# Adding layer 0's causal mask on GpSimd instead of TensorE, with a new instruction order

## The edit

The second product of each score unit is gone. GpSimd adds the mask (`causal_f`, 0 or -1e30) into the last 128 columns of the pair's `corr`, in place, behind `spread`; VectorE's add of `corr` now waits for that. The first two pairs of a batch are spread and masked at score steps 0 and 1, each later pair is masked at the even turn step two pairs ahead. All four main order strings are new; the orders named LAST and TAIL are unchanged.

```diff
@@ GpSimd
-                                   ALU.mult).then_inc(corr_ready, 1)
+                                   ALU.mult).then_inc(corr_made, 1)
+
+            def bar(b, p):
+                pool.wait_ge(corr_made, units(b, PAIRS, p + 1))
+                diag = corr[:, p % 2, :, 1:WG, :].rearrange("p h w r -> p h (w r)")
+                pool.tensor_tensor(diag, diag, causal_f.unsqueeze(1).broadcast_to([P, 2, P]), ALU.add).then_inc(corr_ready, 1)
@@ GpSimd, step_a
-                if kind == "score" and i < 2:
-                    spread(b, i)
+                if kind == "score" and i == 0:
+                    spread(b, 0)
+                    spread(b, 1)
+                if kind == "score" and i == 1:
+                    bar(b, 0)
+                    bar(b, 1)
                 if kind == "turn" and i % 2:
                     window(b, i // 2)
+                if kind == "turn" and i % 2 == 0 and i // 2 + 2 < PAIRS:
+                    bar(b, i // 2 + 2)
@@ TensorE, scores
-                          start=True, stop=False)
-                pe.matmul(scores_at(u)[:, n - P:n], ident_b[:], causal[:], start=False, stop=True).then_inc(score_mm, 1)
+                          start=True, stop=True).then_inc(score_mm, 1)
@@ the orders, of which only the first runs of each are shown
 TENSOR_ORDER = """
-    a2 b2 a5 b3 a11 b1 a9 b1 a3 b1 a3 b2 a3 b2 a3 b2 a3 b2 a3 b1 a8 b3 a4 b3 a3 b1 a1 b2 a4 b1 a1 b2 a12 b2 a3 b3 a3
+    a2 b5 a7 b1 a5 b2 a4 b2 a3 b2 a3 b1 a1 b1 a2 b2 a5 b1 a4 b3 a3 b3 a1 b3 a4 b3 a3 b5 a1 b1 a2 b2 a2 b1 a2 b3 a6
...
 SCALAR_ORDER = """
-    b1 a4 b2 a3 b2 a18 b2 a6 b1 a17 b9 a4 b2 a2 b2 a1 b1 a3 b1 a3 b1 a6 b3 a6 b1 a3 b1 a2 b1 a1 b2 a5 b1 a1 b1 a5 b1
+    b3 a1 b2 a9 b2 a3 b1 a18 b9 a5 b5 a4 b2 a2 b5 a1 b1 a3 b3 a2 b1 a1 b2 a6 b4 a5 b2 a1 b2 a5 b1 a1 b1 a3 b1 a2 b1
...
 POOL_ORDER = """
-    a2 b1 a1 b3 a194 b119 a6 b10 a7"""
+    b1 a2 b3 a195 b119 a6 b10 a7"""
...
 VECTOR_ORDER = """
-    a2 b2 a5 b2 a6 b1 a11 b1 a9 b4 a3 b2 a3 b2 a3 b2 a3 b1 a4 b3 a2 b1 a6 b3 a4 b1 a5 b2 a7 b3 a5 b1 a3 b2 a4 b3 a8
+    b2 a1 b2 a2 b1 a4 b1 a11 b4 a3 b2 a3 b2 a3 b2 a4 b1 a2 b4 a6 b4 a3 b2 a3 b6 a3 b3 a1 b1 a5 b2 a3 b4 a4 b1 a2 b1
...
```

More of the change, by code:

```diff
@@ L70 @@
 TENSOR_ORDER = """
-    a2 b2 a5 b3 a11 b1 a9 b1 a3 b1 a3 b2 a3 b2 a3 b2 a3 b2 a3 b1 a8 b3 a4 b3 a3 b1 a1 b2 a4 b1 a1 b2 a12 b2 a3 b3 a3
-    b1 a6 b3 a6 b3 a6 b1 a6 b2 a2 b2 a4 b1 a3 b1 a2 b2 a4 b3 a5 b3 a1 b2 a1 b1 a2 b1 a1 b1 a1 b1 a1 b3 a5 b5 a1 b2
-    a1 b1 a1 b1 a1 b2 a1 b1 a5 b3 a2 b3 a3 b1 a2 b2 a1 b3 a6 b2 a1 b3 a3 b1 a3 b3 a1 b2 a2 b1 a2 b5 a1 b1 a1 b1 a1
-    b1 a3 b3 a3 b3 a2 b1 a4 b4 a7 b5 a1 b1 a2 b5 a6"""
+    a2 b5 a7 b1 a5 b2 a4 b2 a3 b2 a3 b1 a1 b1 a2 b2 a5 b1 a4 b3 a3 b3 a1 b3 a4 b3 a3 b5 a1 b1 a2 b2 a2 b1 a2 b3 a6
+    b1 a1 b1 a1 b1 a1 b2 a3 b1 a6 b3 a2 b2 a2 b1 a7 b2 a1 b1 a2 b2 a1 b1 a3 b3 a3 b2 a3 b1 a6 b1 a2 b1 a1 b1 a3 b2
+    a2 b1 a4 b3 a2 b2 a2 b1 a7 b3 a1 b2 a3 b1 a1 b1 a2 b2 a3 b3 a5 b2 a1 b2 a1 b1 a2 b1 a2 b3 a3 b1 a1 b1 a2 b1 a4
+    b1 a1 b1 a1 b1 a1 b2 a3 b1 a6 b2 a3 b3 a9 b3 a3 b1 a3 b1 a2 b1 a3 b1 a3 b1 a5 b5 a2 b1 a5 b5 a1"""
 TENSOR_LAST = """
@@ L79 @@
 SCALAR_ORDER = """
-    b1 a4 b2 a3 b2 a18 b2 a6 b1 a17 b9 a4 b2 a2 b2 a1 b1 a3 b1 a3 b1 a6 b3 a6 b1 a3 b1 a2 b1 a1 b2 a5 b1 a1 b1 a5 b1
-    a1 b1 a6 b4 a3 b1 a3 b1 a6 b3 a5 b1 a6 b2 a1 b3 a3 b2 a2 b1 a1 b4 a5 b2 a1 b3 a3 b3 a3 b5 a3 b1 a2 b2 a1 b2 a5
-    b2 a1 b5 a4 b1 a2 b3 a3 b1 a2 b2 a1 b3 a5 b2 a1 b1 a3 b4 a2 b2 a1 b4 a3 b2 a2 b4 a7 b4 a10 b10 a9"""
+    b3 a1 b2 a9 b2 a3 b1 a18 b9 a5 b5 a4 b2 a2 b5 a1 b1 a3 b3 a2 b1 a1 b2 a6 b4 a5 b2 a1 b2 a5 b1 a1 b1 a3 b1 a2 b1
+    a6 b4 a4 b2 a3 b5 a6 b1 a5 b2 a1 b2 a3 b1 a2 b1 a1 b2 a4 b1 a2 b1 a3 b1 a2 b1 a6 b4 a4 b2 a2 b2 a1 b2 a3 b1 a2
+    b1 a1 b3 a3 b1 a2 b2 a1 b2 a3 b1 a2 b1 a1 b2 a5 b2 a1 b2 a4 b1 a1 b1 a1 b2 a5 b1 a1 b1 a3 b1 a2 b1 a4 b2 a3 b2
+    a6 b4 a16 b10 a9"""
 SCALAR_LAST = """
@@ L93 @@
 VECTOR_ORDER = """
-    a2 b2 a5 b2 a6 b1 a11 b1 a9 b4 a3 b2 a3 b2 a3 b2 a3 b1 a4 b3 a2 b1 a6 b3 a4 b1 a5 b2 a7 b3 a5 b1 a3 b2 a4 b3 a8
-    b1 a3 b2 a1 b2 a6 b2 a6 b2 a5 b2 a3 b1 a3 b1 a1 b2 a2 b3 a4 b3 a2 b3 a3 b1 a1 b2 a2 b3 a4 b3 a2 b4 a3 b2 a3 b3
-    a3 b3 a1 b3 a2 b1 a3 b1 a1 b1 a5 b3 a1 b1 a2 b2 a3 b3 a1 b1 a2 b2 a4 b6 a2 b4 a3 b1 a3 b5 a4 b6 a6 b3 a7 b3 a1
-    b1 a1 b1 a1 b1 a1 b2 a7"""
+    b2 a1 b2 a2 b1 a4 b1 a11 b4 a3 b2 a3 b2 a3 b2 a4 b1 a2 b4 a6 b4 a3 b2 a3 b6 a3 b3 a1 b1 a5 b2 a3 b4 a4 b1 a2 b1
+    a4 b3 a2 b1 a6 b2 a6 b4 a3 b2 a3 b3 a3 b1 a3 b2 a6 b3 a3 b1 a1 b1 a2 b1 a4 b3 a2 b1 a6 b2 a6 b5 a3 b1 a3 b3 a3
+    b1 a1 b2 a2 b3 a4 b2 a2 b1 a3 b3 a1 b1 a2 b1 a3 b1 a3 b4 a4 b1 a2 b1 a4 b2 a2 b1 a3 b1 a3 b1 a9 b5 a13 b9 a8 b2
+    a2 b1 a1 b2 a1 b1 a1 b2 a5"""
 VECTOR_LAST = """
@@ L277, in build @@
         c_mm, cT_ev_a, cT_ev_v, ct_mm, cN_ev = sem("c_mm"), sem("cT_ev_a"), sem("cT_ev_v"), sem("ct_mm"), sem("cN_ev")
-        corr_ready, score_mm, near_added = sem("corr_ready"), sem("score_mm"), sem("near_added")
+        corr_made, corr_ready, score_mm, near_added = sem("corr_made"), sem("corr_ready"), sem("score_mm"), sem("near_added")
         max_ready, exp_done = sem("max_ready"), sem("exp_done")
```

## The computation

```python
rel_idx = jnp.clip(r[None, :] - r[:, None], -CLIP, CLIP) + CLIP      # CLIP = 16
a_k = rel_k[rel_idx]
scores = jnp.einsum('bhid,bhjd->bhij', q, k) + jnp.einsum('bhid,ijd->bhij', q, a_k)
causal = jnp.triu(jnp.ones((n, n), dtype=bool), k=1)
scores = jnp.where(causal[None, None], -jnp.inf, scores)
attn = jax.nn.softmax(scores / jnp.sqrt(jnp.float32(d)), axis=-1)
```

## The kernel as it stood

| | before |
|---|---|
| median of 3 runs | 1887.54 us (1887.45 to 1887.9) |
| profiled execution: its own time / span | 1889.0 / 1887.2 us |
| mean granted TensorE clock | 0.896 |
| TensorE products busy | 1579.9 us (84%), 13868 instructions |
| VectorE busy | 1135.0 us (60%), 3165 instructions |
| ScalarE busy | 878.3 us (47%), 2103 instructions |
| GpSimd busy | 688.8 us (37%), 1035 instructions |

### Profiler output for the unedited kernel

One profiled execution on the slowest core, in us unless ns is written; L12 is line 12 of the kernel. 1 busy time (PEld: TensorE's weight loads), 2 busy tenths in 40 slices (PEclk: granted clock), 3 DMA queues, 4 the chain that ended last, 5 costly groups with the idle time before them and its releaser, 6 DMA issues. The chain is left out here.

```text
span 1887.2 us, 40037 instructions
## 1 busy us (share of the span) xinstructions
PE 1579.9 (84%) x13868; PEld 1117.8 (59%) x13868; DVE 1135.0 (60%) x3165; ACT 878.3 (47%) x2103; POOL 688.8 (37%) x1035
## 2 busy tenths in 40 slices
PE   5986999699969996999699969996999685998540
PEld 3554667467746774677467746773677364776330
DVE  4766765776577657765776577656765642333453
ACT  2542574257425742574257425742573271665220
POOL 4543331533153315332533253324321202443664
PEclk7997999799979996999799969996999797999775
DMA  4930000000010001000000000000000000221211
GB/s 162 408 123 23 19 1 19 34 16 4 18 35 14 6 18 35 12 8 18 35 12 7 18 29 10 10 18 12 2 1 2 27 1 15 59 60 43 73 57 47
DMA packets 59924, 71.23 MB, mean 38 GB/s; under 512 B 9168, under 2 KB 50128, under 8 KB 59600
## 3 DMA queue, kind: packets, MB, share of 16 engines
q1 hardware_dynamic: 51408, 58.18, 9.0%
q0 software_dynamic: 4096, 8.40, 1.5%
q10 hardware_dynamic: 4224, 2.10, 0.4%
HBM read 31.15 MB, written 37.49 MB: 36 GB/s over the span
## 5 line engine op out<-in xcount | busy, mean ns | idle before, releaser
L518 POOL TENSOR_TENSOR pwin<-probT,second_sb 128x256 f32<-128x256 f32 x256 | 166.3, 650 | 740.9 <-DVE probT L1143 739.8
L922 ACT ACTIVATE prob<-psa,negmax 128x384 f32<-128x384 f32 (+3 forms) x512 | 266.8, 527 | 149.8 <-DVE negmax L1113 145.9
L1109 DVE TENSOR_TENSOR psa<-psa,corr 128x144 f32<-128x144 f32 (+1 forms) x512 | 159.1, 311 | 207.8 <-PE psa L634 203.2
L1113 DVE TENSOR_REDUCE negmax<-psa 128x1 f32<-128x384 f32 (+3 forms) x512 | 251.5, 491 | 17.5
L646 PE MATMUL psa<-first_sb,prob 128*128 128x128 f32 x1280 | 236.7, 284 | 8.1 <-DVE probT L1143 4.3
L507 POOL TENSOR_TENSOR corr<-cN,second_sb 128x288 f32<-128x288 f32 (+1 forms) x256 | 197.4, 772 | 19.8 <-DVE psa L1109 12.0
L942 ACT ACTIVATE probT<-psa 128x128 f32<-128x128 f32 (+3 forms) x256 | 111.9, 437 | 190.9 <-PE psa L646 184.7
L662 PE MATMUL psa<-probT,vp 128*32 128x128 f32 x2560 | 192.8, 281 | 1.2 <-ACT ctx_all L929 0.9
L632 PE MATMUL psa<-ks,qs 48*128 48x384 bf16 (+3 forms) x512 | 162.2, 317 | 37.3 <-ACT prob L922 31.0
L758 PE MATMUL psb<-p1T,v 128*128 128x128 f32 x1280 | 187.6, 277 | 0.1
L736 PE MATMUL psb<-k,q 128*128 128x128 f32 (+3 forms) x512 | 185.7, 446 | 1.2 <-DVE q L1280 0.9
(11 more groups left out here) (212 smaller groups left out, 2706.7 us busy)
## 6 DMA issues: line engine op xcount, KB each, us to landing
sent<-x SPq DMA_DIRECT2D x37, 512.0 KB, 13.5
qk_parts<-p SPq DMA_DIRECT2D x16, 384.0 KB, 2.9
qs<-qk_parts SPq DMA_DIRECT2D x192, 32.0 KB
ks<-qk_parts SPq DMA_DIRECT2D x192, 32.0 KB
ks<-sent SPq DMA_DIRECT2D x78, 64.0 KB, 1.7
sent<-ks SPq DMA_DIRECT2D x78, 64.0 KB, 1.6
we_sb<-in_we SPq DMA_DIRECT2D x1, 4352.0 KB, 16.0
x_sb<-in_x SPq DMA_DIRECT2D x8, 256.0 KB, 2.7
```

The source lines that it names most:

```text
L518: ins = pool.tensor_tensor(pwin[:, p % 2, :, 0:P], probT[:, p % 2, :, t, :], nearT[:, 0:P].unsqueeze(1).broadcast_to([P, 2, P]), ALU.mult)
L922: act.activation(prob[:, u // 2 % 2, u % 2, 0:n], scores_at(u)[:, 0:n], ACT.Exp, bias=negmax[:, u // 2, u % 2:u % 2 + 1]).then_inc(exp_don ...
L1109: dve.tensor_tensor(scores_at(u)[:, n - nw:n], scores_at(u)[:, n - nw:n], corr[:, u // 2 % 2, u % 2, w0:WG, :].rearrange("p w r -> p (w r) ...
L1113: dve.tensor_reduce(negmax[:, u // 2, u % 2:u % 2 + 1], scores_at(u)[:, 0:n], AX.X, ALU.max, negate=True).then_inc(max_ready, 1)
```

## Measured

The edit cost 3.0% of the run time.

The changed kernel takes 1943.84 us (median of 4 runs, 1943.02 to 1945.29) against 1887.72 us of the kernel before in the same session: ratio 1.0297, 95% interval 1.028 to 1.0313. It is 3% slower.

The account below looks back on a forecast made before the run. TensorE was taken to bound the stretches where layer 0's attention runs beside layer 1's. From 1887.5 us, 27 us of mask products and 5 us of earlier VectorE start were subtracted, adds and order near nothing: 1855 us, range 1830 to 1881.

Parts of the forecast that it names:

- The new instruction order I put at nothing, give or take 12 us.: All four engines' rewritten queue orders: claimed to add 0 us, within 12 us either way.
- 512 x 0.07 = 36 us of TensorE's queue: TensorE's queue: 512 mask products removed, each said to occupy the in-order array for 0.07 us at full clock.
- 27 us would count: Three quarters of the 36 us of mask products, counted as lying where TensorE is the limit.
- 5 us more by VectorE's earlier start: Stretches where TensorE waits: a 0.17 us shorter way from score product to VectorE's add saves some 5 us.
- is busy for 99.58 of 100 us: One stretch of layer 0's attention beside layer 1's, at granted clock 1.00: TensorE taken as the bound.
- off the path: GpSimd's 256 added mask adds, about 0.65 us each, 166 us in all: nearly all expected to cost no time.
- The 6 us put down for a pair: GpSimd's mask add stands about one pair, taken as 6 us, before its result is used.
- The strongest way to the other side: GpSimd's extra 0.65 us per pair delays window products or corrections; about 1903 us; slower by over 0.2%: 0.10.
- 0.2 us per pair at the window products: In the slower case TensorE waits this much more than it gains: 256 x 0.2 = 51 us against 36 saved.

## Afterwards

### Why the prediction was wrong

The change made the kernel 3% slower (1887.7 to 1943.8 us) where 1855 us was forecast, outside the range. The main cause is the new instruction order, and in it one collision on GpSimd: the eight indirect DMAs that send a batch's rows to the experts stand in front of the reciprocal root of layer 0's second layer norm, and their row numbers come some 9 us later in the batch than before. At one batch's end the root's statistics were ready at 549.1 us and the DMAs held GpSimd until 556.3 us; VectorE and ScalarE waited in turn, and TensorE sat idle for 12.4 us where it had been 0.7 us before. Four measurements carry it. With the new order alone, the mask still on TensorE, the kernel took 1949.0 us against 1888.8. With GpSimd's mask alone, in the old order, it took 1892.0 against 1888.8. With the whole change but the eight DMAs moved to the middle of the next batch it took 1894.0 against 1892.5, and VectorE's wait for the root fell from 55.3 to 12.2 us over six batches. With the whole change but the routing steps moved back ahead of the feed-forward on TensorE and VectorE it took 1914.0 against 1888.8.

Point by point:

- "The new instruction order I put at nothing, give or take 12 us." This is the step that failed. It was a sentence without a row behind it, and the order measured +60 us. The full diff held what was needed: expanding the strings into steps shows that TensorE's routing product moved from ahead of layer 0's first layer norm to behind the first two groups of its feed-forward products, while GpSimd's string kept the DMAs ahead of the root; and a timeline of one batch's end before the change shows that the DMAs ended 0.1 us ahead of the statistics that the root needs. There was no slack for a later start.
- "512 x 0.07 = 36 us of TensorE's queue", of which 27 us would count, and 5 us more by VectorE's earlier start. The mask product does take 0.07 us between starts, but without it the next product takes longer until its own successor starts (0.27 us in place of 0.22 at one place). What remains is 0.025 us for each mask product: 48 score tiles at full clock took 110.6 us with them and 109.4 us without. With the mask left out altogether, nothing in its place, the kernel was 10 us faster (1878.6 against 1888.8). The term of 27 us was mis-sized by nearly three. Of the 5 us no run shows anything: the first batch's attention, in which TensorE is idle for 5 of 75 us, took 97.4 us with the mask product and 97.5 us without. Even with a harmless order the forecast of 1855 us was out of reach. A start-to-start distance up to the next product was read as the saving, and the one after that was not looked at.
- A possible reason is that the next product's weights were loaded behind the mask product; no run shows it. The Trainium skill, "TensorE: Matmul & The Clock Gate", section "Back-to-back issue gap", says that the spacing of a stream of weight loads and products is set by both. The trace agrees in so far as a median of 0.068 us shrinks to 0.019 us one product later; which resource it is was only argued.
- TensorE "is busy for 99.58 of 100 us" and so bounds the attention. With the mask left out, a window of 95 us in the attention is still 94.45 us busy, with 797 products, where it was 94.58 us with 831. The Trainium skill, "Perfetto Trace Analysis", section "Identifying the Most-Contended Engine", says that the busy share of products is no good measure of how close TensorE is to its limit, since they are pipelined; the trace agrees, with the two busy times above. The sum of recorded lengths did not tell what a product less is worth.
- GpSimd's adds "off the path". In the old order VectorE waited for them for 3.6 us in six batches, and 48 score tiles at full clock took 109.4 us with them and 109.4 us without any mask, so there they are off it. (The 6 us put down for a pair were too long: 24 pairs took 110.6 us, 4.6 us each.) Still that kernel is 13 us behind the one without any mask (1892.0 and 1878.6). 10 us of it lies in three batches that take 191.1 to 191.3 us from one feed-forward to the next, in place of 187.3 to 188.3 us without a mask, and in which TensorE ran at half clock for 24 us after the opening, in place of 14. Whether GpSimd's adds cause that was not tried.
- "The strongest way to the other side" named GpSimd in trouble with its indirect DMAs under a new order, and 1903 us. The place was near, the mechanism was another: not 0.2 us per pair at the window products, but 9 us once per batch at a layer norm's root, and half-clock time on top.

Where the time of a batch went, by the starts of layer 0's score tiles and feed-forward products, in us, as means over batches 2 to 5:

| | feed-forward to 3rd tile | to the 13th tile | to the 61st tile | to the next feed-forward | whole batch |
|---|---|---|---|---|---|
| kernel before | 13.6 | 20.9 | 110.6 | 44.2 | 189.3 |
| whole change | 26.8 | 27.4 | 104.2 | 39.0 | 197.3 |
| with the routing early | 18.6 | 27.0 | 104.2 | 43.3 | 193.0 |
| with the DMAs later | 19.5 | 27.5 | 104.2 | 38.8 | 190.0 |

The new order is not slow in the middle of the attention: TensorE gets through these 48 tiles 6.4 us sooner, of which 1.2 us is the mask product, because work of layer 1 is placed elsewhere. Its order string puts 17 steps of the preparation and of layer 1 ahead of the 13th tile, where there were 8, and up to there the batch takes longer. The late routing even helps ahead of the feed-forward, where the batch takes 39.0 us with it and 43.3 us without. Behind the feed-forward it costs 8.2 us (26.8 against 18.6), of which 7.3 us go when the DMAs are moved away from the root. That explains most of why the earlier routing recovers only 30 us, and the later DMAs nearly all.

What stays open: with the routing early, the batch takes 11.1 us longer up to the 13th tile than before, and the steps moved there save only 5.2 us in the middle; what makes up the difference was not found. With the routing early and the opening put back as well, TensorE's wait in front of the next batch's preparation fell (28.1 to 3.0 us) and the time stayed (1915.7 against 1892.5 us): the batch took 4.9 us less up to the third tile and 4.3 us more from there to the 13th.

### What to carry to other kernels

When a diff rewrites the order of in-order queues, expand the orders into steps around the sync points and find, for each engine, what now stands in front of an operation that others wait for; eight indirect DMAs of 1.25 us each were harmless here only in the hole where they lay. Price a removed product by the start of the second product behind it, not of the next, and by a long stretch of the limiting engine where the two traces are at hand. And split a change that has a rewrite and a new order into its two halves at once: two runs did it here.

### What the runs showed of the hardware

At one batch's end of the changed kernel an indirect DMA held GpSimd for 0.95 to 1.12 us, with 0.30 us between two, 10.0 us for the eight in a row, during which nothing else of its queue ran. The Trainium skill, "TensorE: Matmul & The Clock Gate", section "Architectural detail: the array is 16× 32×32, not 1× 128×128", gives GpSimd a "per-Q7 strict FIFO", first in, first out; the trace agrees, with the root's statistics ready at 549.13 us and the root at 556.33.

Time at TensorE's half clock (1.2 in place of 2.4 GHz) has a price of its own. The kernel with GpSimd's mask in the old order shows the same stretch of two batches (units 8 to 16 of the attention), with nearly the same number of products: one at full clock in 20.8 us, one at 0.81 in 23.6 us.

```profile
556.50:577.30 20.80, 19.75 (x133) 11.15 (x131) 16.15 (x31) 8.26 (x15) 9.19 (x16) 1.00 0.01 2
745.00:768.60 23.60, 23.40 (x131) 12.71 (x130) 16.01 (x30) 8.52 (x15) 9.19 (x16) 0.81 0.00 1
```

At the same batch's end of the changed kernel the granted clock fell to the lower level at 555.4 us, with TensorE idle since 550.6 us. It stayed there for 24 us, of which 7.6 us lie in TensorE's stall of 12.35 us in front of the next batch's preparation. In the kernel before, with a stall of 0.73 us at that place, it fell at 545.9 us and stayed for 10 us. Over the whole execution the changed kernel had 100 us more at half clock (493 and 393 us by the mean clocks).
